# The second adapter products of gate and up as a pair of 64-row products

**Profile.** How to read it: one execution, slowest core, us unless ns; L and a number is a source line. 1 busy time by engine, 2 the same in 40 slices (tenths; PEclk the granted TensorE clock), 3 DMA queues, 4 the chain that set the end, 5 groups by cost and what they waited for, 6 DMA issues and landing times.

```text
span 980.3 us, 16647 instructions
## 1 busy us (share of the span) xinstructions
PE 961.5 (98%) x5527; PEld 868.8 (89%) x5527; DVE 461.9 (47%) x870; ACT 340.0 (35%) x611; POOL 0.9 (0%) x7
## 2 busy tenths in 40 slices
PE   6989999999999999999999999999999999999998
PEld 5779999899899899899899899899898999998897
DVE  4854445344445344455344454344454444454433
ACT  4643334333334232334232334233334233343221
POOL 0000000000000000000000000000000000000000
PEclk9899999999999999999999999999999999999999
DMA  8854432334432434432434422434422334423300
GB/s 234 242 113 86 93 74 69 79 56 92 92 70 66 85 56 92 92 69 59 91 57 92 92 62 67 81 67 92 91 62 68 74 74 92 85 61 75 58 23 21
DMA packets 47521, 81.03 MB, mean 83 GB/s; under 512 B 12337, under 2 KB 31794, under 8 KB 45458
## 3 DMA queue, kind: packets, MB, share of 16 engines
q1 hardware_dynamic: 47506, 80.84, 38.0%
HBM read 72.42 MB, written 8.39 MB: 82 GB/s over the span
## 4 chain that ended last, share of the span: by engine, by line
PE 94%; DMA 2%; DVE 2%; SPq 1%; issue 0%; ACT 0%; ACTq 0%
PE d_banks L815 28%; PE gu_ps L767 17%; PE gu_ps L765 16%; PE gu_ps L764 16%; PE gu_ps L779 4%; PE gu_ps L781 4%; PE tr_ps L790 4%; DMA stage<-in_w_down 1%; DMA b_raw<-in_b_all 1%; PE d_banks L834 1%; PE d_banks L836 1%; PE t_bank L744 1%; PE mix_ps L847 1%; PE mix_ps L846 1%; PE mix_ps L848 1%; DVE b_gu L554 1%
## 5 line engine op out<-in xcount | busy, mean ns | idle before, releaser
L764 PE MATMUL gu_ps<-wgu_hi,xt_hi 128*128 128x480 f32 x768 | 300.1, 391 | 2.2 <-issue 1.3
L767 PE MATMUL gu_ps<-wgu_hi,xt_lo 128*128 128x480 f32 x768 | 293.2, 382 | 0.0
L765 PE MATMUL gu_ps<-wgu_lo,xt_hi 128*128 128x480 f32 x768 | 292.2, 381 | 0.0
L386 ACT ACTIVATE at_hi<-tr_ps 128x384 fp32r<-128x384 f32 (+2 forms) x128 | 55.3, 459 | 323.1 <-PE tr_ps L790 323.1
L764 PEld LDWEIGHTS gu_ps<-wgu_hi,xt_hi 128*128 128x128 f32 x768 | 145.1, 189 | 24.9 <-DVE wgu_lo L554 2.0
L554 DVE TENSOR_TENSOR at_lo<-tr_ps,at_hi 128x384 fp32r<-128x384 f32 (+2 forms) x128 | 63.8, 519 | 216.0 <-ACT at_hi L386 212.1
L767 PEld LDWEIGHTS gu_ps<-wgu_hi,xt_lo 128*128 128x128 f32 x768 | 144.6, 188 | 22.5
L765 PEld LDWEIGHTS gu_ps<-wgu_lo,xt_hi 128*128 128x128 f32 x768 | 145.0, 189 | 20.2
L815 PE MATMUL d_banks<-wd_hi,at_hi 128*128 128x256 f32 (+2 forms) x704 | 156.8, 303 | 0.6 <-DVE wd_lo L554 0.6
L815 PE MATMUL d_banks<-wd_lo,at_hi 128*128 128x256 f32 (+2 forms) x704 | 150.9, 295 | 0.0
L815 PE MATMUL d_banks<-wd_hi,at_lo 128*128 128x256 f32 (+2 forms) x704 | 150.8, 295 | 0.0
(11 more groups left out here) (61 smaller groups left out, 660.6 us busy)
## 6 DMA issues: line engine op xcount, KB each, us to landing
b_raw<-in_b_all SPq DMA_DIRECT2D x128, 204.0 KB, 5.8
a_raw<-in_a_all SPq DMA_DIRECT2D x128, 152.0 KB, 2.3
xt_raw<-in_x_cols SPq DMA_DIRECT2D x32, 256.0 KB, 6.6
xr<-in_x_rows SPq DMA_DIRECT2D x32, 256.0 KB, 2.9
out<-xr SPq DMA_DIRECT2D x32, 256.0 KB, 6.8
stage<-in_w_down SPq DMA_DIRECT2D x8, 256.0 KB, 4.4
mix_raw<-in_w_mix SPq DMA_DIRECT2D x128, 4.0 KB, 2.4
stage<-in_w_gu SPq DMA_DIRECT2D x8, 240.0 KB, 6.6
```

The source lines that it names most:

```text
L386: return nc.scalar.activation(dst, src, ACT.Copy)
L764: nc.tensor.matmul(ps, xt_hi[:, p, c, :], w_hi, start=(c == 0), stop=False)
L765: nc.tensor.matmul(ps, xt_hi[:, p, c, :], w_lo, start=False, stop=False)
L767: last = nc.tensor.matmul(ps, xt_lo[:, p, c, :], w_hi, start=False, stop=(j == 0 and c == HC - 1))
```

**Timings so far.**

| | before |
|---|---|
| median of 3 runs | 983.32 us (982.93 to 983.38) |
| span of the profiled execution | 980.3 us |
| that execution's chain of waits | TensorE 94%, DMA 2%, VectorE 2% |
| TensorE (PE) busy | 961.5 us, 98%, 5527 matmuls |
| TensorE weight loads (PEld) | 868.8 us, 89%, mean 189 ns for the dense ones |
| VectorE (DVE), ScalarE (ACT) busy | 461.9 us (47%), 340.0 us (35%) |
| granted TensorE clock | 0.9 or more of full speed in 39 of the 40 slices, 0.8 in one |
| b_raw loads | 128 issues, 204.0 KB, 5.8 us to landing |

**Task.**

```python
def lora_add(base, inp, A, B):          # SCALE = 0.5
    Ab, Bb = A[layer_idx][lora_indices], B[layer_idx][lora_indices]
    t = jnp.einsum('bri,bni->bnr', Ab, inp)
    return base + jnp.einsum('bor,bnr->bno', Bb, t) * SCALE
gate = lora_add(jnp.einsum('bnh,fh->bnf', x, W_gate), x, A_gate, B_gate)   # H = 512, F = 1376
up = lora_add(jnp.einsum('bnh,fh->bnf', x, W_up), x, A_up, B_up)
act = jax.nn.silu(gate) * up
x = x + lora_add(jnp.einsum('bnf,hf->bnh', act, W_down), act, A_down, B_down)
x = x + jnp.einsum('bct,bcd->bdt', x, weights[condition])
```

**Patch.** The high part of the gate's factors now lies on partitions 0 to 63 and that of the up product's on 64 to 127, for every tile; their low remainders lie on the other half. The second product takes only the 64 rows that hold the high part: gate and up each use one half of TensorE. Slices are converted with two instructions on each engine, one per matrix, and a sample's factors are loaded with three DMAs where one did it. The down product's factors get a buffer of their own. In the program's order all four adapter products of a slice now stand together: those of slice 0 ahead of the rest of the previous tile's down product, and those of slice 1 behind the dense block of slice 1's up.

```diff
+    B_LD = 16 * 3 * SAMPLES
-        b_raw = sb("b_raw", [P, BROW])
+        b_raw = sb("b_raw", [P, 2, F])
+        bd_raw = sb("bd_raw", [P, H])
+        def b_rows(g):
+            return (slice(0, SR), slice(SR, P)) if g == 0 else (slice(SR, P), slice(0, SR))
...
                 for s in range(SAMPLES):
+                    row = b_all[bass.ds(which[s], 1)].rearrange("a r n -> (a r) n")
                     at = SR * tile.parity + RANK * s
-                    sp.dma_start(b_raw[at:at + RANK, :],
-                                 b_all[bass.ds(which[s], 1)].rearrange("a r n -> (a r) n")
-                                 ).then_inc(b_ld[tile.parity], 16)
+                    for g in range(2):
+                        sp.dma_start(b_raw[SR * g + RANK * s:SR * g + RANK * (s + 1), tile.parity, :],
+                                     row[:, F * g:F * (g + 1)]).then_inc(b_ld[tile.parity], 16)
+                    sp.dma_start(bd_raw[at:at + RANK, :], row[:, BD0:]).then_inc(b_ld[tile.parity], 16)
...
             def b_slice(tile, j, first=False):
...
-                hi(b_gu[half, :, gu_cols(j)],
-                   b_raw[half, 0:2 * F].rearrange("p (g f) -> p g f", g=2)[:, :, gu_cols(j)]
-                   ).then_inc(b_hi_done, 1)
+                for g in range(2):
+                    own_rows, _ = b_rows(g)
+                    hi(b_gu[own_rows, g, gu_cols(j)], b_raw[own_rows, tile.parity, gu_cols(j)]
+                       ).then_inc(b_hi_done, 1)
...
             def b_slice(tile, j):
-                half, other = b_half(tile)
-                dve.wait_ge(b_hi_done, tile.times(NS, j + 1))
-                lo(b_gu[other, :, gu_cols(j)],
-                   b_raw[half, 0:2 * F].rearrange("p (g f) -> p g f", g=2)[:, :, gu_cols(j)],
-                   b_gu[half, :, gu_cols(j)]).then_inc(b_done, 1)
+                for g in range(2):
+                    own_rows, other = b_rows(g)
+                    dve.wait_ge(b_hi_done, tile.times(2 * NS, 2 * j + g + 1))
+                    last = lo(b_gu[other, g, gu_cols(j)], b_raw[own_rows, tile.parity, gu_cols(j)],
+                              b_gu[own_rows, g, gu_cols(j)])
+                last.then_inc(b_done, 1)
...
-            def adapt(tile, j, g):
-                if g == 0:
-                    if j == 0:
-                        pe.wait_ge(tt_done, tile.times(1, 1))
-                    pe.wait_ge(b_done, tile.times(NS, j + 1))
-                ps = gu_out(j, g)
-                nc.tensor.matmul(ps, tt_hi[:, g, :], b_gu[:, g, gu_cols(j)], start=False, stop=False,
-                                 skip_group_check=(j == 0))
-                nc.tensor.matmul(ps, tt_lo[:, g, :], b_gu[:, g, gu_cols(j)], start=False, stop=True,
-                                 skip_group_check=(j == 0)).then_inc(up_mm if g else gate_mm, 1)
+            def adapt(tile, j):
+                if j == 0:
+                    pe.wait_ge(tt_done, tile.times(1, 1))
+                pe.wait_ge(b_done, tile.times(NS, j + 1))
+                for g in range(2):
+                    nc.tensor.matmul(gu_out(j, g), tt_hi[:, g, :], b_gu[:, g, gu_cols(j)], start=False,
+                                     stop=False, skip_group_check=(j == 0))
+                for g in range(2):
+                    rows, _ = b_rows(g)
+                    nc.tensor.matmul(gu_out(j, g), tt_lo[rows, g, :], b_gu[rows, g, gu_cols(j)], start=False,
+                                     stop=True, skip_group_check=(j == 0)).then_inc(up_mm if g else gate_mm, 1)
...
                 t_transpose(i, first=head)
                 if prev:
                     down(i - 1, 2, head=second, part=slice(0, 3))
-                adapt(i, 0, 0)
+                adapt(i, 0)
                 if prev:
                     down(i - 1, 2, head=second, part=slice(3, None))
-                adapt(i, 0, 1)
-                adapt(i, 1, 0)
                 dense(i, 1, 1, head=head)
-                adapt(i, 1, 1)
+                adapt(i, 1)
                 act_transpose(i, 0, head=head)
...
-                adapt(i, 2, 0)
-                adapt(i, 2, 1)
+                adapt(i, 2)
```

More of the change, by code:

```diff
@@ L410, in b_slice @@
             def b_slice(tile, j, first=False):
-                half, _ = b_half(tile)
-                act.wait_ge(b_ld[tile.parity], tile.of_parity(16 * SAMPLES))
+                act.wait_ge(b_ld[tile.parity], tile.of_parity(B_LD))
                 if not first:
                     act.wait_ge(up_mm, tile.times(NS, j + 1 - NS))
-                hi(b_gu[half, :, gu_cols(j)],
-                   b_raw[half, 0:2 * F].rearrange("p (g f) -> p g f", g=2)[:, :, gu_cols(j)]
-                   ).then_inc(b_hi_done, 1)
+                for g in range(2):
+                    own_rows, _ = b_rows(g)
+                    hi(b_gu[own_rows, g, gu_cols(j)], b_raw[own_rows, tile.parity, gu_cols(j)]
+                       ).then_inc(b_hi_done, 1)
             def b_down(tile, first=False):
                 half, _ = b_half(tile)
-                act.wait_ge(b_ld[tile.parity], tile.of_parity(16 * SAMPLES))
+                act.wait_ge(b_ld[tile.parity], tile.of_parity(B_LD))
                 if not first:
                     act.wait_ge(d_mm, tile.times(1))
-                hi(b_dn[half, :], b_raw[half, BD0:]).then_inc(bd_hi_done, 1)
+                hi(b_dn[half, :], bd_raw[half, :]).then_inc(bd_hi_done, 1)
             def mix(tile, first=False):
@@ L583, in b_down @@
                 dve.wait_ge(bd_hi_done, tile.times(1, 1))
-                lo(b_dn[other, :], b_raw[half, BD0:], b_dn[half, :]).then_inc(bd_done, 1)
+                lo(b_dn[other, :], bd_raw[half, :], b_dn[half, :]).then_inc(bd_done, 1)
             def mix(tile):
```

**After the run.** Change in run time: +2.8%.

| | before | after |
|---|---|---|
| median | 983.12 us | 1010.64 us (1009.72 to 1011.27) |
| ratio | | 1.0275, 95% interval 1.0262 to 1.0288 |
| span of the profiled execution | 980.3 us | 1008.7 us |
| distance from tile to tile in the middle | 29.57 us | 30.41 us |

A forecast was written before the change was run, and what follows sets the result against it. The prediction took TensorE, busy for 98% of the span, to bound the kernel. 20 us saved by pairing, less 13 us for two waits and 4 us for a longer start, gave 3 us faster: 980 us, range 966 to 997.

The forecast's parts named there:

- TensorE bounds the kernel: Whole kernel: TensorE busy for 98% of the span, 29.6 us a tile, no steady-state wait; the change acts on its stream directly.
- Two 64-row products on opposite halves: Second gate and up products of each slice, in different banks: run together, they save 0.63 us a tile, 20 us in 32.
- Passing to half height and back: TensorE's stream runs dry between full-height and half-height products: 0.16 us a passage, six passages, 0.96 us a tile; chance 0.35.
- The likeliest case: Whole kernel: 20 us saved, 13 us lost to two waits, 4 us to the start; net 3 us faster, 980 us.
- the strongest way to slower: TensorE's passages between full and half height cost more than the 0.63 us a tile earned; about 997 us, chance 0.35.
- Slice 0's silu makes a dense block wait: The dense block reusing the gate product's bank comes 0.61 us sooner, that product 0.19 us later: about 0.2 us wait.
- The next tile's factor conversions: On ScalarE and VectorE, behind slice 1's later silu, they push tdt_lo to about 517.5; TensorE loses about 0.2 us a tile.
- The start grows by 3 to 4 us: Kernel start: twelve DMA issues in place of four lengthen a chain that stands on this load for 8.83 us.
- With the passages charged: Slower case: six passages cost 0.96 us a tile and hide part of the two waits; about 997 us, chance 0.35.
- the two waits: TensorE's waits for slice 0's silu and for tdt_lo, about 0.2 us each, together 0.4 us a tile, 13 us.

**Why the prediction was wrong.**

The prediction was 980 us, slightly faster, within 966 to 997; measured were 1010.64 us. The main cause of the slowdown is that TensorE has to pass from 128-row to 64-row products and back in each of 96 groups: that costs 0.35 us a group, 33.6 us in all, measured by leaving a single 64-row product in each group with nothing paired (1019.32 against 985.71 us). The pairing earns 20.5 us (998.85 with the pair against 1019.32 with the single one). The rest is a wait that the new order makes, 11.8 us, and a longer start, 2.8 us. Together they are 27.7 us, against 27.5 measured. That sum closes by construction, as the same runs stand in it with both signs. What bears the prices out by themselves is a kernel that issues the pair twice: it took 22.4 us more than the changed one (1033.02 against 1010.64 us) for 96 further pairs with no further passage, near the 20.5 us.

- *TensorE bounds the kernel, so what its stream saves or loses counts in full.* Right: 96 further pairs lengthened the kernel by 0.23 us each, as much as one product's slot in a full stream (0.22 us).
- *Two 64-row products on opposite halves run at the same time and save 0.63 us a tile, 20 us.* Right. The pairing was worth 20.5 us, and the two products of a pair start at the same time in the trace.
- *Passing to half height and back was left out of the sum.* This is the step that failed. The likeliest case put this term at nothing. It was named as the strongest way to slower, with 0.16 us a passage, 0.96 us a tile from the part by which a product's record outlasts its slot, and given a chance of 0.35. Measured are 0.35 us for a passage there and back, 1.05 us a tile. So the size worked out from the kernel before was within a tenth, and it was left at zero although 0.63 us of gain can't cover it. In the changed kernel's trace TensorE's weight loads sit idle ahead of the first 64-row load for 0.31 us on average (30.1 us in 96) for no named reason, and ahead of the first load behind the pair for 0.2 us (21.0 us in 95), where in the kernel before every load in the same place runs one product ahead. The Trainium skill ("TensorEngine Tiling (Array Packing)", Key Properties) says that a change of tiling mode, as against a change of tile alone, drains TensorE. The trace agrees on both halves of that: with the pair issued twice there is no such wait between one pair and the next, though both change from one half to the other. A step between 128 and 96 rows, which both kernels make, brings no wait either.
- *Slice 0's silu makes a dense block wait 0.2 us a tile.* No kernel measured has this wait from tile to tile. In the changed kernel the passage seems to hide it: the down product behind the pair starts 0.39 us after it (522.93 to 523.32), where before it started 0.19 us after the product ahead of it, and the dense block's weight load then starts 0.06 us after the silu's end (524.02 to 524.08). Without those 0.20 us it would come 0.14 us too early, which is an estimate from these rows. With full-height products in the new order the silu started 0.38 us behind the first second product, not 0.47, and the load came 0.13 us after its end (542.32 to 542.45).
- *The next tile's factor conversions, pushed behind slice 1's silu, delay tdt_lo and cost 0.2 us a tile.* The mechanism was right, the size too small: with the down adapter's intermediate (tdt) converted ahead of those factors on both engines the kernel took 998.85 us, so the wait cost 11.8 us, 0.38 us for each of 31 tiles. Against slice 1's second up product tdt_lo was to end 1.3 us later than before (0.9 us for the conversion, 0.4 us by which TensorE is ahead); it ended 1.8 us later, 6.36 us behind it (527.35 to 533.71) where it had been 4.59 (512.31 to 516.90). The conversions had grown by the split, from 0.90 to 1.11 us on ScalarE for slice 0, and the silu in front of them started 0.52 us behind the pair, later than behind a full product.
- *The start grows by 3 to 4 us, by the DMA issues in front of a load on which its chain stands.* The size was nearly right: with second products over 128 rows and tdt converted first the kernel took 985.71 us, 2.8 us over the kernel before, and tiles in the middle were as close together as before (29.57 us). In the chain of that kernel's first 64 us the issues of the factor loads hold 15% of the time, 9.7 us, where they held 4.5%, 2.9 us. The load itself, 13.8% before, has left the chain. No kernel tried the loads or the split conversions alone, so their shares of the 2.8 us stay open.
- *With the passages charged they hide part of the two waits, and the time is 997.* The sum gives 997 only if both waits vanish whole: 983.3 - 20 + 30.7 + 3.5 = 997.5. By the estimate above the passage hid the wait behind slice 0's silu, but not the one for tdt_lo, which it lengthened: 17.2 us in all with the pair, 14.7 with full-height products. With this wait added at its measured 11.8 us the same terms give 1009.3, within 2 us of the measured time.

**What to carry to other kernels.**

A half-height pair in a stream of full-height products has to be charged with the way in and out, here 0.35 us, more than the 0.22 us that one pair of 480 columns saves. By these numbers, two pairs in a row would save 0.44 us and pay 0.35 us for one passage there and back; no kernel here replaced four full products in a row, so that stands as an estimate. When products move later on one engine, follow the engines that work in order behind them: one conversion that stood behind two others cost 11.8 us, and a swap of two calls on each of the two converting engines cured it.

**What the runs showed of the hardware.**

- A weight load for the same height runs ahead of its product, under the one before it: with the pair issued twice, the second pair's loads start at 539.59 and its products at 539.81. Across a change from 128 to 64 rows the load starts with its product (both at 534.87 in the changed kernel), and the silu that waits for this product starts 0.52 us behind it instead of 0.42 with 128 rows.
- A change from 128 to 96 rows brings no such wait: before, the 96-row load starts at 507.70 for a product that starts at 507.89.
- The wait ahead of the first 64-row load doesn't depend on pairing: it was 30.1 us with the pair, 30.7 us with a single half-height product, and 30.4 us with two pairs, in 96 groups each time. The loads' idle time is not the price itself: ahead of and behind the pair it is 51.1 us in all, where the passages cost 33.6 us.
- That idle time is not in the matmul's busy share, which read 98% before and after. The loads' busy share fell from 89% to 83%, and the loads' waits gave the cause away.
